# A mixture-of-experts stage on pairs of 16-bit floats scaled by powers of two from each expert's weights, in place of rounded 32-bit pairs

**Trace summary.** One profiled execution on the slowest core, in us unless ns is written; L12 is line 12 of the kernel. 1 busy time (PEld: TensorE's weight loads), 2 busy tenths in 40 slices (PEclk: granted clock), 3 DMA queues, 4 the chain that ended last, 5 costly groups with the idle time before them and its releaser, 6 DMA issues.

```text
span 1903.6 us, 30090 instructions
## 1 busy us (share of the span) xinstructions
PE 1787.1 (94%) x10902; PEld 1099.1 (58%) x10903; DVE 1054.7 (55%) x2190; ACT 622.2 (33%) x1287; POOL 357.5 (19%) x443
## 2 busy tenths in 40 slices
PE   4799999999999999999999999999999999839996
PEld 2575555565445754456544566445664556539996
DVE  7888888753445534355334553344543566627775
ACT  2554445432122322123321223112241121216663
POOL 1111222203556200000000000000000031325555
PEclk9799999999999999999999999999999999959998
DMA  8950000003443100000000000000000011754543
GB/s 260 336 188 1 2 2 1 2 1 133 138 138 127 66 1 1 1 1 1 2 1 1 1 1 2 1 0 1 1 1 1 23 54 37 299 188 76 84 76 54
DMA packets 74241, 109.57 MB, mean 58 GB/s; under 512 B 12077, under 2 KB 65112, under 8 KB 72818
## 3 DMA queue, kind: packets, MB, share of 16 engines
q1 hardware_dynamic: 49724, 49.17, 8.3%
q0 software_dynamic: 18368, 38.09, 8.0%
q10 hardware_dynamic: 6006, 20.40, 2.8%
HBM read 43.59 MB, written 65.05 MB: 57 GB/s over the span
## 4 chain that ended last, share of the span: by engine, by line
PE 72%; issue 14%; POOL 7%; DVE 4%; ACT 1%; DMA 1%; POOLq 1%; ACTq 0%; DVEq 0%
PE bank L1682 37%; PE bank L1706 26%; PE bank L1657 5%; PE bank L1732 3%; POOL out L649 3%; POOL slot_in L626 2%; POOL tick L648 1%; DMA out<-slot_y,dest 1%; ACT stage L1378 0%; DVE st L707 0%; DVE hot_key L901 0%; POOL rstd L618 0%; PE bank L1769 0%; DVE hot_row L897 0%; DMA e_dst<-in_dst 0%
## 5 line engine op out<-in xcount | busy, mean ns | idle before, releaser
L1682 PE MATMUL bank<-adj,r_hi 128*128 128x512 fp8e4 (+4 forms) x2100 | 729.4, 352 | 0.0
L1682 PE MATMUL bank<-adj,r_lo 128*128 128x512 fp8e4 (+4 forms) x2016 | 701.5, 352 | 0.0
L1682 PEld LDWEIGHTS bank<-adj,r_hi 128*128 128x128 f16 x2100 | 205.4, 98 | 181.5
L1682 PEld LDWEIGHTS bank<-adj,r_lo 128*128 128x128 f16 x2016 | 197.2, 98 | 172.7
L787 DVE SCALAR_TENSOR_TENSOR m_lo<-bank,msg_unit,m_hi 128x512 f16<-128x512 f32 (+4 forms) x84 | 57.2, 681 | 284.3 <-ACT m_hi L1308 283.9
L1706 PE MATMUL bank<-x_hi,wht_hi 128*128 128x512 f16 (+4 forms) x504 | 177.8, 353 | 0.7 <-DVE m_lo L787 0.7
L1706 PE MATMUL bank<-x_hi,wht_lo 128*128 128x512 f16 (+4 forms) x504 | 177.8, 353 | 0.0
L1706 PE MATMUL bank<-x_lo,wht_hi 128*128 128x512 f16 (+4 forms) x504 | 177.8, 353 | 0.0
L1706 PE MATMUL bank<-m_hi,wct_hi 128*128 128x512 f16 (+4 forms) x504 | 177.7, 353 | 0.0
L1706 PE MATMUL bank<-m_hi,wct_lo 128*128 128x512 f16 (+4 forms) x504 | 177.6, 352 | 0.0
L1706 PE MATMUL bank<-m_lo,wct_hi 128*128 128x512 f16 (+4 forms) x504 | 177.6, 352 | 0.0
(11 more groups left out here) (310 smaller groups left out, 2884.6 us busy)
## 6 DMA issues: line engine op xcount, KB each, us to landing
slot_in<-fill_rows SPq DMA_DIRECT2D x2, 13520.0 KB, 65.4
ffn_scratch<-pair POOLq DMA_DIRECT2D x32, 512.0 KB, 3.3
ffn_w<-ffn_scratch ACTq DMA_DIRECT2D x8, 2048.0 KB, 18.7
x_rows<-in_L_ffn_W POOLq DMA_DIRECT2D x32, 256.0 KB, 3.9
slot_x<-slot_in SPq DMA_DIRECT2D x30, 260.0 KB, 3.2
xa<-in_x ACTq DMA_DIRECT2D x2, 1536.0 KB, 12.3
x<-in_x SPq DMA_DIRECT2D x1, 3072.0 KB
out<-x SPq DMA_DIRECT2D x4, 512.0 KB
```

The costliest lines, as they stand in the source:

```text
L1682: last = mm(bank[f][:, 0:n], r[:, q, f * P:(f + 1) * P], c, start=q == 0 and i == 0, stop=q == NT - 1 and i == len(todo) - 1)
```

**Timings so far.**

| what | value |
|---|---|
| median of 3 runs | 1904.7 us (1903.87 to 1906.11) |
| profiled execution, its own time | 1905.45 us |
| its span in the profile | 1903.6 us |
| TensorE busy over the span | 1787.1 us (94%) |
| VectorE, ScalarE, GpSimd busy | 1054.7, 622.2, 357.5 us |
| mean granted TensorE clock | 0.975 of full speed |
| 1640 to 1700 us: TensorE busy, DMA share, granted clock | 22.96 of 60 us, 0.80, 0.64 |
| 1750 to 1850 us: TensorE busy, granted clock | 99.7 of 100 us, 1.00 |
| HBM read and written | 43.59 and 65.05 MB |

**Computes.**

```python
for _ in range(6):
    h = jnp.maximum(node_feats @ W1.T + b1, 0.0) @ W2.T + b2
    msg = jax.ops.segment_sum(h[src], dst, num_segments=n_nodes)
    ... # gates r, z, n from msg and node_feats
    node_feats = (1.0 - z) * n + z * node_feats
...
gate_logits = x_flat @ Wg + bg + bias
topk_vals, topk_idx = jax.lax.top_k(gate_logits, TOP_K)
topk_w = jax.nn.softmax(topk_vals, axis=-1)
combine = (jax.nn.one_hot(topk_idx, NUM_EXPERTS, dtype=x.dtype) * topk_w[..., None]).sum(axis=1)
h = jax.nn.relu(jnp.einsum('td,edh->teh', x_flat, W1) + b1)
y = jnp.einsum('teh,ehd->ted', h, W2) + b2
out = jnp.einsum('ted,te->td', y, combine)
```

**Change tried.** The expert stage takes 16-bit floats for both parts of inputs, hidden values and weights. Before the split, GpSimd reads all expert weights once more, sums their squares per expert over partitions (with a trip through DRAM), takes the root and from its exponent makes powers of two (`w_mul`, `hid_unit`, `out_unit`); the chunks are multiplied by them ahead of the split, and the inverse factors ride on the ReLU of ScalarE and on the sum of VectorE. All eight experts' weights are loaded at one place. GpSimd has one more wait ahead of the first scatter of a tile. The full diff also puts an older table of ones in the place of all_ones and adds the buffers of the new steps.

```diff
--- before.py
+++ after.py
@@ -96,6 +96,11 @@
 BLOCKS = NX * HT
 CHUNKS = 2 * DT * NX
 LEAD = GATE_OPS
+PIECE = HID
+PER_LAYER = NX * D * HID // P // PIECE
+PIECES = 2 * PER_LAYER
+X2S = 2048.0
+SCALE_STEPS = 2 * (2 * PER_LAYER - 1 + 10) + 1 + 7 + 12 + 3 + 9
 
 
 def gnn_ffn(nc, x, src, dst, W1, b1, W2, b2, W_ih, b_ih, W_hh, b_hh, Wg, bg, bias, F1, fb1, F2, fb2, out):
@@ -323,12 +337,10 @@
         ffn = ExitStack()
         fb = allocator(ffn)
         ffn_w = [None] * NX
-        for e in range(NX - 2, NX):
-            ffn_w[e] = fb(f"ffn_w{e}", [P, 2, 2, DT * HID], F32R)
         slot_x = fb("slot_x", [P, TT, ROW], F32)
         slot_y = [fb(f"slot_y{j}", [P, D], F32) for j in range(TT)]
-        xt_hi = fb("xt_hi", [P, DT, TILE], F32R)
-        xt_lo = fb("xt_lo", [P, DT, TILE], F32R)
+        xt_hi = fb("xt_hi", [P, DT, TILE], F16)
+        xt_lo = fb("xt_lo", [P, DT, TILE], F16)
         meta = fb("meta", [P, MAX_TILES + 2, TT, 3], F32)
         meta_now = fb("meta_now", [P, TT, 3], F32)
...
@@ -339,14 +351,14 @@
         tick = fb("tick", [P, TT], F32)
         tock = fb("tock", [P, TT], F32)
         ended = fb("ended", [P, 1], F32)
-        h_hi = fb("h_hi", [P, HT, TILE], F32R)
+        h_hi = fb("h_hi", [P, HT, TILE], F16)
         skip_to(fb, "to_adj", at_adj)
-        for e in range(NX - 2):
-            ffn_w[e] = fb(f"ffn_w{e}", [P, 2, 2, DT * HID], F32R)
+        for e in range(NX):
+            ffn_w[e] = fb(f"ffn_w{e}", [P, 2, 2, DT * HID], F16)
         skip_to(fb, "to_messages", at_messages)
         out_bias = fb("out_bias", [P, NX, D], F32)
         act_h = fb("act_h", [P, HT, TILE], F32)
-        h_lo = fb("h_lo", [P, HT, TILE], F32R)
+        h_lo = fb("h_lo", [P, HT, TILE], F16)
         assert used[0] <= at_build
         ffn.close()
 
@@ -357,8 +369,9 @@
             return ffn_w[e][:, 1, i, h * D:(h + 1) * D]
 
         slot_in = nc.dram_tensor("slot_in", (NX * CAP, ROW), F32, kind="Internal").ap()
-        ffn_dram = nc.dram_tensor("ffn_scratch", (NX, P, 2, 2, DT * HID), F32, kind="Internal").ap()
+        ffn_dram = nc.dram_tensor("ffn_scratch", (NX, P, 2, 2, DT * HID), F16, kind="Internal").ap()
         plane_dram = [nc.dram_tensor(f"plane_scratch{i}", (P, NT, ACOLS), F16, kind="Internal").ap() for i in range(2)]
+        tops_dram = nc.dram_tensor("tops_scratch", (P, 3), F32, kind="Internal").ap()
         started = nc.dram_tensor("started", (TT, NX), F32, kind="Internal").ap()
         x_kept = [nc.dram_tensor(f"x_kept{i}", (P, DT * NPAD), F16, kind="Internal").ap() for i in range(2)]
         bound_dram = nc.dram_tensor("bound_scratch", (SL_T * P, 2), I32, kind="Internal").ap()
@@ -593,19 +605,78 @@
                     pool.dma_start(raw[c % 2].rearrange("p (t d) -> p t d", t=2),
                                    F2[e, h0:h0 + 2 * P, :].rearrange("(t p) d -> p t d", p=P)).then_inc(sem(f"chunk_in{c % 2}"), 16)
 
+            scaled = [0]
+
+            def scale_step(ins):
+                scaled[0] += 1
+                ins.then_inc(sem("w_scale"), 1)
+                pool.wait_ge(sem("w_scale"), scaled[0])
+
+            def load_piece(i):
+                whole_w = (F1, F2)[i // PER_LAYER].rearrange("e i o -> (e i o)").rearrange("(p n) -> p n", p=P)
+                c0 = i % PER_LAYER * PIECE
+                pool.dma_start(raw[i % 2], whole_w[:, c0:c0 + PIECE]).then_inc(sem(f"chunk_in{i % 2}"), 16)
+
+            def fold_sum(table, n):
+                while n > 1:
+                    n //= 2
+                    scale_step(pool.tensor_tensor(table[:, 0:n], table[:, 0:n], table[:, n:2 * n], ALU.add))
+
+            scale_step(pool.memset(root[:], 0.5))
+            pool.dma_start(bias_piece[:], fb1.rearrange("e h -> (e h)").rearrange("(p n) -> p n", p=P)).then_inc(sem("small_moved"), 16)
+            load_piece(0)
+            for i in range(PIECES):
+                if i + 1 < PIECES:
+                    load_piece(i + 1)
+                pool.wait_ge(sem(f"chunk_in{i % 2}"), 16 * (i // 2 + 1))
+                if i % PER_LAYER == 0:
+                    scale_step(pool.tensor_tensor(fold, raw[i % 2], raw[i % 2], ALU.mult))
+                else:
+                    scale_step(pool.tensor_tensor(raw[i % 2], raw[i % 2], raw[i % 2], ALU.mult))
+                    scale_step(pool.tensor_tensor(fold, raw[i % 2], fold, ALU.add))
+                if i % PER_LAYER == PER_LAYER - 1:
+                    fold_sum(fold, PIECE)
+                    scale_step(pool.tensor_copy(own_top[:, i // PER_LAYER:i // PER_LAYER + 1], fold[:, 0:1]))
+            pool.wait_ge(sem("small_moved"), 16)
+            scale_step(pool.tensor_tensor(bias_piece[:], bias_piece[:], bias_piece[:], ALU.mult))
+            fold_sum(bias_piece, NX * HID // P)
+            scale_step(pool.tensor_copy(own_top[:, 2:3], bias_piece[:, 0:1]))
+            pool.dma_start(tops_dram, own_top[:]).then_inc(sem("small_moved"), 16)
+            pool.wait_ge(sem("small_moved"), 32)
+            pool.dma_start(all_top[:], tops_dram.rearrange("(a p) k -> a (p k)", a=1).broadcast_to([P, 3 * P])).then_inc(sem("small_moved"), 16)
+            pool.wait_ge(sem("small_moved"), 48)
+            tops = all_top[:].rearrange("p (e r k) -> p k e r", e=NX, k=3)
+            for n in (8, 4, 2, 1):
+                for k in range(3):
+                    scale_step(pool.tensor_tensor(tops[:, k, :, 0:n], tops[:, k, :, 0:n], tops[:, k, :, n:2 * n], ALU.add))
+            for k in range(3):
+                scale_step(pool.tensor_copy(w_top[:, k:k + 1, :], tops[:, k:k + 1, :, 0]))
+            scale_step(pool.tensor_tensor(w_top[:], w_top[:], root[:].broadcast_to([P, 3, NX]), ALU.pow))
+            scale_step(pool.tensor_scalar(w_mul[:, 0, :], w_top[:, 0, :], 16.0, None, ALU.mult))
+            scale_step(pool.tensor_tensor(w_top[:, 2, :], w_top[:, 2, :], w_mul[:, 0, :], ALU.add))
+            scale_step(pool.tensor_scalar(w_exp[:], w_top[:].bitcast(I32), 2.0 ** -23, 67.0, ALU.mult, ALU.max))
+            scale_step(pool.tensor_scalar(w_mul[:].bitcast(I32), w_exp[:], float(-(1 << 23)), float(268 << 23), ALU.mult, ALU.add))
+            scale_step(pool.tensor_scalar(w_top[:].bitcast(I32), w_exp[:], float(1 << 23), float(-(14 << 23)), ALU.mult, ALU.add))
+            scale_step(pool.tensor_tensor(hid_unit[:], w_mul[:, 2, :], w_top[:, 0, :], ALU.mult))
+            scale_step(pool.tensor_scalar(hid_unit[:], hid_unit[:], 1.0 / X2S, None, ALU.mult))
+            scale_step(pool.tensor_tensor(out_unit[:], w_top[:, 2, :], w_top[:, 1, :], ALU.mult))
+
+            assert scaled[0] == SCALE_STEPS
             load_chunk(0)
             for c in range(CHUNKS):
                 e, k = c // 4, c % 4
                 if c + 1 < CHUNKS:
                     load_chunk(c + 1)
-                pool.wait_ge(sem(f"chunk_in{c % 2}"), 16 * (c // 2 + 1))
+                pool.wait_ge(sem(f"chunk_in{c % 2}"), 16 * (PIECES // 2 + c // 2 + 1))
                 if c:
                     pool.wait_ge(sem("chunk_stored"), 16 * c)
+                pool.tensor_scalar(raw[c % 2], raw[c % 2], w_mul[:, k // DT, e:e + 1], None, ALU.mult).then_inc(sem("chunk_hi"), 1)
+                pool.wait_ge(sem("chunk_hi"), 2 * c + 1)
                 pool.tensor_copy(pair[:, 0, :], raw[c % 2]).then_inc(sem("chunk_hi"), 1)
-                pool.wait_ge(sem("chunk_hi"), c + 1)
-                pool.tensor_tensor(pair[:, 1, :], raw[c % 2], pair[:, 0, :].bitcast(F32), ALU.subtract).then_inc(sem("chunk_lo"), 1)
+                pool.wait_ge(sem("chunk_hi"), 2 * c + 2)
+                pool.tensor_tensor(pair[:, 1, :], raw[c % 2], pair[:, 0, :], ALU.subtract).then_inc(sem("chunk_lo"), 1)
                 pool.wait_ge(sem("chunk_lo"), c + 1)
-                pool.dma_start(ffn_dram[e, :, k // DT, :, (k % DT) * HID:(k % DT + 1) * HID], pair[:].bitcast(F32)).then_inc(sem("chunk_stored"), 16)
+                pool.dma_start(ffn_dram[e, :, k // DT, :, (k % DT) * HID:(k % DT + 1) * HID], pair[:]).then_inc(sem("chunk_stored"), 16)
 
             pool.wait_ge(sem("chunk_lo"), CHUNKS)
             pool.wait_ge(sem("hid_bias_t"), 1)
@@ -645,6 +716,8 @@
                     for j in range(TT):
                         pool.wait_ge(sem("ticks"), TT * n + (j + 1))
                         pool.wait_ge(sem(f"y_ready{j}"), n + 2)
+                        if j == 0:
+                            pool.wait_ge(sem("y_out1"), pool.snap(n * 16 + 16))
                         pool.tensor_tensor(tick[:, j:j + 1], valid[:], valid[:], ALU.mult).then_inc(sem("ticks"), 1)
                         pool.indirect_dma_start(out[:], bass.IndirectOffsetOnAxis(ap=dest[j][:, 0:1], axis=0), slot_y[j][:], None,
                                                 bounds_check=N - 1, oob_is_err=False, compute_op=ALU.add).then_inc(sem(f"y_out{j}"), 16)
@@ -1156,7 +1229,9 @@
             for u in range(EARLY, USES):
                 relu_lo(USES * LAST + u, u)
             dve.wait_ge(sem("hid_bias_t"), 1)
```

(47 more changed lines are left out.)

**Estimate beforehand.** The prediction took a loop over DMA landing, closed by GpSimd's added wait, to bound the expert tiles at 6.45 us plus perhaps 0.05. 1904.7 + 8 - 1.5 gave about 1911 us, range 1901 to 1918.

**After the run.** Slower: a run takes 0.59% more time than it did.

The changed kernel took 1914.83 us (median of 4 runs, 1914.64 to 1919.04) against 1904.28 us (1902.5 to 1906.11) for the kernel before. The ratio is 1.0059, 95% interval 1.0047 to 1.0071: slower by about 10.5 us. The profiled execution took 1914.64 us, with a span of 1912.9 us against 1903.6 us before (an execution of 1905.45 us, 1.2 us above its kernel's median).

A forecast was written before the change was run, and what follows sets the result against it.

The forecast's parts named there:

- The sum: Whole kernel: 1904.7 us before, plus 8 us in the expert tiles, minus 1.5 us ahead of them, about 1911 us.
- TensorE sets the pace of the tiles before the change: Expert stage from about 1719 us, 29 tiles: TensorE busy 49.98 of 50 us with 426 matmuls.
- A 16-bit matmul takes 105 ns in place of 117: Expert tiles: 256-column matmuls at some 105 ns, so 48 of them shrink from about 5.6 to 5.05 us.
- Alone, the 16-bit parts would save some 14 us: Expert tiles without the added wait: TensorE's tile falls from 6.1 to some 5.6 us, saving about 14 us.
- The wait closes a loop of landing, small operation and second issue, 6.45 us: Expert tiles: 3.8 us landing, 0.71 to first scatter, 1.94 to second; 6.45 us a tile replaces 6.20.
- 0.05 us for late landings: Expert tiles: perhaps 0.05 us more a tile for landings of up to 6.0 us, which no slack takes up.
- Half the bytes of weights, sent earlier, bring 1 to 2 us ahead of the tiles: Ahead of the expert stage: last row scatters and first tile's load meet less traffic, 1 to 2 us off.
- Nothing changes behind the tiles: From the last scatter to the kernel's end: the forecast had no term there.
- GpSimd's scale work costs nothing: Ahead of the tiles: some 160 small steps and a third step per chunk fit GpSimd's idle time; no cost.
- The way to the other side, shorter landings and 1894 us: Expert tiles: landings shorten to about 3.2 us, kernel some 1894 us; faster was given 0.17.
- a loop of 5.85: Expert tiles: loop over the DMA in us if landings shorten to about 3.2 us, kernel some 1894 us.

**Why the prediction was right.**

The forecast was 1911 us in a range of 1901 to 1918, slower; 1914.8 us was measured. The main cause of the measured outcome is the new wait of GpSimd for the landing of the scatter before. Taken out of the changed kernel it leaves 1900.4 us, 14.4 us less; put alone into the old kernel it gives 1914.3 us where that kernel takes 1904.3. The direction and the mechanism were right. The sum came out 4 us low: the tiles cost 9.9 us more where 8 were taken, 0.8 us were added behind them, and the traced execution of the kernel before lies 1.2 us above its median, so the medians differ by more than the traces.

- **TensorE sets the pace of the tiles before the change.** Right. It was busy 99.74 of 100 us between 1750 and 1850 us.
- **A 16-bit matmul takes 105 ns in place of 117.** Too low: 109 against 118 ns. The 105 came from a row that was misread. It was taken as 1902 matmuls of 16-bit floats, 447 columns on average, in the graph steps between 1000 and 1350 us. By shapes there are 1003 of 512 columns, 576 of 384, 170 of 310 and 150 of 256, which is 435 on average, and over half of them have 8-bit operands. So the 183 ns of each make 0.42 ns a column and 108 ns for 256. With four transposes a tile this makes 5.7 us and not 5.6, seen with a plain write in place of the accumulate, where TensorE is busy 99.74 of 100 us at 5.71 us a tile. The Trainium skill, TensorE: Matmul & The Clock Gate, section Back-to-back issue gap, gives 262 cycles for 256 columns, which makes 109 ns at 2.4 GHz, an estimate from that figure; the trace agrees.
- **Alone, the 16-bit parts would save some 14 us.** This step was too large. Without the wait the kernel is only 3.9 us faster than before (ratio 0.9979, interval 0.9970 to 0.9989), at 5.94 us a tile. With the plain write, where TensorE binds, the 16-bit kernel is 10 us faster (1894.3 us, one run), so the matmuls' own share was nearer 10 us than 14. For the rest the trace without the wait gives a reason that no run took apart: VectorE still waits once a tile for the landing of its second buffer (25.4 us in 29 waits; 2.7 us in 7 with the plain write) and works in order, so the step overlooked that a quicker TensorE can run into the DMA at 5.9 us, before its own 5.7. With the wait in place this price plays no part in the sum, so the miss stayed out of the forecast.
- **The wait closes a loop of landing, small operation and second issue, 6.45 us.** The mechanism was right: 27 of 29 waits ahead of a tile end on a landing, and the 32-bit kernel slows down the same way (6.50 us a tile). The loop was sized a little too small: it measured 6.55 us on average, and with 0.05 us for late landings 6.50 was taken. Its parts average 3.75 us from the second scatter's issue to the small operation of the next tile, 0.73 us to that tile's first scatter and 2.06 us to its second; taken were 3.8, 0.71 and 1.94. So the term that was too small is the second issue. Its 1.94 us was read from one tile; over all tiles of the kernel before it averages 1.99. In the changed kernel, between 1744 and 1795 us, it is 2.15 to 2.19 us, as the small operation between the two scatters takes 0.96 to 1.01 us there and not 0.76. It runs at other moments of VectorE's work than before; why that lengthens it wasn't tested. So the tiles cost 9.9 us more and not 8.
- **Half the bytes of weights, sent earlier, bring 1 to 2 us ahead of the tiles.** Not shown. The DMA share between 1640 and 1700 us did fall, from 0.80 to 0.48, and the first scatter came 1.4 us earlier after the change. But with only the wait taken out, where all that lies ahead of the tiles is the same, it came at 1720.0 us, 0.6 us later than before, and with the plain write at 1722.5 us. That the term matched one trace is luck. The granted clock between 1700 and 1750 us differs too: 0.97 in the changed kernel, 0.96 in the old kernel with the wait (first scatter at 1719.4), 0.92 before (1719.4), 0.90 without the wait, 0.88 with the plain write. Where it is lower the first scatter is later or as late; whether the clock makes it so was not tested.
- **Nothing changes behind the tiles.** The sum had no term there. From the last scatter to the end the changed kernel takes 9.6 us and the one before 8.8: the last scatter took about 3.6 us to land and not 2.8.
- **GpSimd's scale work costs nothing.** Right. It adds 163 us of busy time (520.7 against 357.5 us), and TensorE's busy time between 450 and 1000 us is the same within 0.7 us of 550. The diff has 114 small steps for it (`SCALE_STEPS`), not some 160, and they run before 1000 us, ahead of the stretch whose idle time was read for them.
- **The way to the other side, shorter landings and 1894 us.** It didn't occur: the smallest landing stayed 2.7 us and the median rose by 0.1. With a plain write, which lands in 2.9 us, the kernel took 1894.3 us, but that agreement is chance: the loop is then some 5.1 us, its issue is shorter too, and TensorE's 5.71 us a tile binds, not a loop of 5.85.

Why such a wait may be wanted is told by the Trainium skill, DMA: Bandwidth & Descriptors, section Rules for kernel authors: an accumulating DMA reads its destination and writes it later, and another accumulate's write that lands in between is lost, so the earlier DMA's semaphore should be waited for. No run here shows such a loss.

**What to carry to other kernels.**

Before a faster form is bought for the busiest engine, add up the loops that pass through a DMA's landing: issue to landing, plus every instruction until the next issue. Here a new edge from one landing to the next issue made a loop of 6.5 us around an engine that needs 5.7, and with that edge in place the kernel took 1914.3 us with the slower matmuls and 1914.8 us with the faster ones. To find whether such an edge is the cause, put it alone into the old kernel and take it alone out of the new one.

In the trace of before, the new wait would have held one turn up by 0.35 us. Where a wait closes a loop, every turn pays that again, since the loop's full length replaces the old period: 28 turns at 0.35 us make 9.8 us, and the tiles took 9.9 us longer. It also swallows what a faster engine would have brought, so against the changed kernel without it the wait costs 14.4 us.

**What the runs showed of the hardware.**

An indirect scatter of 128 rows of 1 KB costs GpSimd 1551 ns for its issue with an accumulate and 996 ns without, and lands 3.9 us against 2.9 us after it (medians of 58; without the accumulate in one run). So the accumulate costs the issuing engine over half a microsecond as well. The two scatters of a tile don't land alike: in three tiles of the changed kernel, between 1777 and 1796 us, the first one landed 4.59 to 4.68 us after its issue, with the second issued 2.15 us behind it, while the second took 3.8 to 3.9 us.
